# A gated-delta decoder layer on one core: the order of the start, and two slots between TensorE's results and VectorE's use of them in the last stage

## The edit

In the first stage, the gates' exponentials and logarithm and the first decay rows come ahead of the last four weight splits, which go in the order 9, 11, 8, 10 (`LATER`), two between decay rows and two in the first head steps. The reciprocal and the transpose for beta come behind the decay rows. The two sums of absolute values for the ternary weights wait for a load each; one is done while the gates' functions run, the other in head step 2; the zeroing of EN moves to head step 3. TensorE's projections wait for 8 splits instead of 12.

In the last stage the feed-forward work of TensorE, ScalarE and VectorE moves by one slot or more, so that VectorE uses a product of `weighted` two slots after it was issued instead of one. The row buffer XC gets a fourth copy. `keep_busy` runs 14 matmuls in each slot of group 0 and none in the others; before it ran 6 or 12 in six of the eight slots of every group. Left out of the diff are the new semaphore names and the places where only `i % 3` becomes `i % 4`.

```diff
--- before.py
+++ after.py
@@ -170,7 +170,7 @@
         HH = [WHF[:, 4096 + 1024 * n:5120 + 1024 * n].bitcast(F16).rearrange("p (f t) -> p f t", f=4) for n in range(2)]
         HL = [WHF[:, 6144 + 1024 * n:7168 + 1024 * n].bitcast(F16).rearrange("p (f t) -> p f t", f=4) for n in range(2)]
         H = [WOF[:, 2048 * n:2048 * n + 2048].rearrange("p (f t) -> p f t", f=4) for n in range(2)]
-        XC = [WOF[:, 4096 + 1024 * n:5120 + 1024 * n].rearrange("p (a e) -> p a e", e=E) for n in range(3)]
+        XC = [WOF[:, 4096 + 1024 * n:5120 + 1024 * n].rearrange("p (a e) -> p a e", e=E) for n in range(4)]
         VBS = [VB, scr(4096, 1152).rearrange("p (n g d) -> p n g d", g=2, d=9)]
         VTS = [XTF[:, 512 * n:512 * n + 512].rearrange("p (b c) -> p b c", c=CD) for n in range(2)]
         QT = [KQ[:, n] for n in range(2)]
...
@@ -259,6 +259,7 @@
         DECB = [BANK[0:2], BANK[5:7]]
         UNITS = G * NP
         FIRST = NP
+        LATER = (9, 11, 8, 10)
         AT_STEP = [1] * 6 + [2] * 11 + [0]
 
         def units_of(v, k):
@@ -321,7 +322,7 @@
                 if g == 4:
                     sp.dma_start(WRAW[0], w2).then_inc(S["ld_tern"], 16)
             sp.wait_ge(S["ln_step"], at(13 * G))
-            sp.dma_start(WRAW[1], w1).then_inc(S["ld_tern"], 16)
+            sp.dma_start(WRAW[1], w1).then_inc(S["ld_tern1"], 16)
             sp.wait_ge(S["gate_v"], at(6))
             sp.dma_start(BED, BET).then_inc(S["st_be"], 16)
             def store_eq(n):
@@ -489,13 +490,13 @@
                     sp.dma_start(VTS[s][64 * n:64 * n + 64], ctxR[i]).then_inc(S[f"ld_vt{s}"], 16)
 
             def rows(i):
-                s = i % 3
-                sp.wait_ge(S[f"st_out{s}"], at(16 * (i // 3)))
+                s = i % 4
+                sp.wait_ge(S[f"st_out{s}"], at(16 * (i // 4)))
                 sp.wait_ge(S["st_x1"], at(48 * (i + 1)))
                 sp.dma_start(XC[s], X1D[i]).then_inc(S[f"ld_y{s}"], 16)
 
             def result(i):
-                s = i % 3
+                s = i % 4
                 sp.wait_ge(S["x3_done"], at(2 * i + 2))
                 sp.dma_start(out[i], XC[s]).then_inc(S[f"st_out{s}"], 16)
 
...
@@ -534,6 +534,7 @@
                 if v is None and k[1] == NH + AHEAD - 1:
                     load_gram((0, 0))
                     store_inverses((0, 0))
+                    sp.wait_ge(S["zero_e"], at(2))
                     sp.wait_ge(S["st_le"], at(16))
                     load_inverses((0, 0))
                     store_norms((0, 0))
@@ -581,15 +582,18 @@
             keys(1)
             attended(1)
             rows(2)
+            rows(3)
+            keys(2)
+            attended(2)
             for i in range(G):
-                if i + 2 < G:
-                    keys(i + 2)
-                    attended(i + 2)
+                if i + 3 < G:
+                    keys(i + 3)
+                    attended(i + 3)
                 result(i)
-                if i + 3 < G:
-                    rows(i + 3)
-            for s in range(3):
-                sp.wait_ge(S[f"st_out{s}"], at(16 * ((G - s + 2) // 3)))
+                if i + 4 < G:
+                    rows(i + 4)
+            for s in range(4):
+                sp.wait_ge(S[f"st_out{s}"], at(16 * (G // 4)))
 
 
         @block.gpsimd
...
@@ -730,12 +734,11 @@
             zero_values(1)
             for i in range(G + 1):
                 live, last, following = i < G, i > 0, i + 1 < G
+                if following:
+                    rstd_rows(i + 1)
                 if last:
                     rstd_half(i - 1, 1)
                     two_parts(i - 1, 0)
-                if following:
-                    rstd_rows(i + 1)
-                if last:
                     biased(i - 1, 1)
                 if live:
                     rstd_half(i, 0)
@@ -767,8 +770,6 @@
                     act.wait_ge(S["tr_done"], at(2 * g + c + 1))
                     A_.activation(XB[:, s, c, :], PJ[2 * s + c][:, :], ACT.Copy).then_inc(S["xh_done"], 1)
                 split(g)
-            for n in range(8, 12):
-                split(n)
 
             act.wait_ge(S["z_done"], at(G))
             act.wait_ge(S["gate_v"], at(2))
@@ -786,7 +787,8 @@
                     ins = A_.activation(EQB[s][:, 8 * i:8 * i + 8, :], DECB[s][i][:, :].rearrange("p (h t) -> p h t", h=8), ACT.Exp)
                 ins.then_inc(S["dec_exp"], 1)
 
-            for n in range(FIRST):
+            for n, c in enumerate(LATER):
+                split(c)
                 exponents(n)
 
             def tap(h, b):
@@ -936,13 +938,13 @@
                     if live:
                         exponentials(i, u)
                         transposed(i, u)
-                    if u in (0, 4) and last:
+                    if u in (1, 5) and last:
                         gelus(i - 1, u // 4)
-                    if u == 2 and last:
+                    if u == 3 and last:
                         ffn_rows(i - 1, 1)
-                    if u == 5 and following:
+                    if u == 4 and following:
                         queries(i + 1)
-                    if u == 6 and live:
+                    if u == 7 and live:
                         ffn_rows(i, 0)
 
 
@@ -988,7 +990,7 @@
                 V_.tensor_copy(ZG[:, NP * g:NP * g + NP, :], BANK[4 + g % 2][:, 0:128].rearrange("p (a n) -> p a n", a=NP)).then_inc(S["z_done"], 1)
 
             def split(n):
-                dve.wait_ge(S["w_hi"], n + 1)
+                dve.wait_ge(S["w_hi"], (n if n < 8 else 8 + LATER.index(n)) + 1)
                 sl = slice((n % 4) * 2048, (n % 4 + 1) * 2048)
                 hi, lo = (WH[:, n // 4, sl], WL[:, n // 4, sl]) if n < 8 else [WOS[:, k].rearrange("p n e -> p (n e)")[:, sl] for k in range(2)]
                 V_.scalar_tensor_tensor(lo, SCR[:, sl], WS, hi, ALU.mult, ALU.subtract).then_inc(S["w_split"], 1)
@@ -1016,19 +1018,18 @@
             za = ZG[:, :, 0:16]
             V_.scalar_tensor_tensor(LTA, za, -1.0, za, ALU.mult, ALU.max).then_inc(S["gate_v"], 1)
             V_.tensor_scalar(LTM, za, 0.0, None, ALU.min).then_inc(S["gate_v"], 1)
-            for n in range(7, 12):
-                split(n)
+            split(7)
             dve.wait_ge(S["gate_s"], at(2))
             V_.tensor_scalar(GEX, GEX, 1.0, None, ALU.add).then_inc(S["gate_v"], 1)
-            dve.wait_ge(S["gate_v"], at(3))
-            V_.reciprocal(BEA.rearrange("p g h a -> p g a h"),
-                          GEX[:, 1].rearrange("p (g a) h -> p g a h", a=NP)).then_inc(S["gate_v"], 1)
+
+            def abs_sum(n):
+                dve.wait_ge(S[("ld_tern1", "ld_tern")[n]], 16)
+                V_.tensor_reduce(SMALL[:, n:n + 1], WRAW[1 - n], AX_X, ALU.add, apply_absolute_value=True).then_inc(S["tern_sum"], 1)
+
+            abs_sum(1)
             dve.wait_ge(S["gate_s"], at(3))
             V_.tensor_tensor(LA, LTM, LTA, ALU.subtract).then_inc(S["gate_v"], 1)
             dve.wait_ge(S["gate_v"], at(4))
-            V_.transpose(BET, BEA.rearrange("p g h a -> p (g h a)")).then_inc(S["gate_v"], 1)
-            dve.wait_ge(S["gate_v"], at(5))
-
             for s in range(2):
                 dve.wait_ge(S[f"st_xh{s}"], at(64))
 
@@ -1038,13 +1039,17 @@
                 V_.tensor_tensor(RHQ[n % 2], CST[:, C_MQ:C_MQ + 64][:, None, :].broadcast_to([P, NH, T]),
                                  LA[:, n, :][:, :, None].broadcast_to([P, NH, T]), ALU.mult).then_inc(S["rhq_done"], 1)
 
-            for n in range(FIRST + AT_STEP[0]):
+            decay_rows(0)
+            decay_rows(1)
+            split(LATER[0])
+            decay_rows(2)
+            split(LATER[1])
+            for n in range(3, FIRST + AT_STEP[0]):
                 decay_rows(n)
-            for u in range(2):
-                V_.memset(EN[u], 0.0).then_inc(S["zero_e"], 1)
-            dve.wait_ge(S["ld_tern"], 32)
-            for n in range(2):
-                V_.tensor_reduce(SMALL[:, n:n + 1], WRAW[1 - n], AX_X, ALU.add, apply_absolute_value=True).then_inc(S["tern_sum"], 1)
+            V_.reciprocal(BEA.rearrange("p g h a -> p g a h"),
+                          GEX[:, 1].rearrange("p (g a) h -> p g a h", a=NP)).then_inc(S["gate_v"], 1)
+            dve.wait_ge(S["gate_v"], at(5))
+            V_.transpose(BET, BEA.rearrange("p g h a -> p (g h a)")).then_inc(S["gate_v"], 1)
 
             def ternary_scales():
                 dve.wait_ge(S["tern_all"], 1)
@@ -1129,18 +1134,25 @@
                     decay_rows(n)
                 if k[1] == 14:
                     lane_scales((0, 0))
+                if k[1] in (0, 1):
+                    split(LATER[2 + k[1]])
                 if k[1] == 2:
+                    abs_sum(0)
+                if k[1] == 3:
+                    for u in range(2):
+                        V_.memset(EN[u], 0.0).then_inc(S["zero_e"], 1)
+                if k[1] == 4:
                     ternary_scales()
-                if k[1] in (3, 5):
-                    ternary(0, k[1] // 4)
```

(92 more changed lines are left out.)

## What the kernel has to compute

```python
def layer(x, ctx):
    n = layernorm(x)
    q, k, v = (silu(causal_conv4(n @ W) + b) for W in (Wq, Wk, Wv))   # 16 heads, DK 128, 256 values per head
    q, k = l2norm(q), l2norm(k)
    alpha, beta = sigmoid(n @ Wa), sigmoid(n @ Wb)                    # the gates
    for t in range(64):                                               # per sequence and head
        state = state * alpha[t]
        err = v[t] - state.T @ k[t]
        state = state + beta[t] * outer(k[t], err)
        o[t] = state.T @ q[t]
    x = x + o @ Wo
    n = layernorm(x)                                                  # 32 query heads of 8, 8 key heads
    x = x + attention(n, ctx, ctx)
    n = layernorm(x)
    return x + gelu(n @ ternary(w1).T + b1) @ ternary(w2).T + b2      # 1024 hidden
```

## The kernel as it stood

| what | value |
|---|---|
| time, median of 3 runs | 2223.04 us (2222.2 to 2226.51) |
| profiled execution's own time, its span | 2228.18 us, 2226.4 us |
| TensorE matmul (PE) busy | 2051.2 us, 92% |
| TensorE weight load (PEld) busy | 1305.6 us, 59% |
| VectorE (DVE) busy | 1842.1 us, 83% |
| ScalarE (ACT) busy | 1538.2 us, 69% |
| GpSimd (POOL) busy | 1026.1 us, 46% |
| mean granted TensorE clock | 0.988 |

### One profiled run, no edit

The page is one execution under the profiler, slowest core; times in us unless marked ns, Lnnn a source line. Parts: engine busy times, 40 slices in busy tenths (PEclk is TensorE's granted clock), DMA queues, the critical chain, the costliest instruction groups (busy, mean ns, idle before and its releaser), DMA issues.

```text
span 2226.4 us, 60471 instructions
## 1 busy us (share of the span) xinstructions
PE 2051.2 (92%) x23040; PEld 1305.6 (59%) x23040; DVE 1842.1 (83%) x2894; ACT 1538.2 (69%) x2881; POOL 1026.1 (46%) x1376
## 2 busy tenths in 40 slices
PE   2389899999999999999999999999998889999997
PEld 2234456565656656566666665656555567777776
DVE  6888898889989899888988888898976666777774
ACT  3488777777777777777777777777766635666664
POOL 1005765372836547292645628273564103334444
PEclk9999999999999999999999999999999969999999
DMA  7536524243233324323332432333242110111100
GB/s 279 203 121 195 167 73 106 79 104 95 74 93 90 98 77 109 96 73 93 94 93 80 104 93 75 95 89 95 64 108 82 42 42 9 42 48 37 37 22 20
DMA packets 360813, 199.90 MB, mean 90 GB/s; under 512 B 304336, under 2 KB 313296, under 8 KB 358608
## 3 DMA queue, kind: packets, MB, share of 16 engines
q1 hardware_dynamic: 360528, 196.04, 31.1%
HBM read 123.87 MB, written 72.09 MB: 88 GB/s over the span
## 4 chain that ended last, share of the span: by engine, by line
PE 70%; ACT 12%; DVE 7%; issue 6%; DMA 2%; POOL 1%; SPq 1%; ACTq 0%; POOLq 0%; DVEq 0%
PE PS L1344 22%; PE PS L1358 14%; PE PS L1422 5%; PE PS L1437 5%; ACT XN L829 4%; PE PS L1395 4%; ACT Y L806 3%; PE PS L1527 3%; DVE Y L1077 3%; PE PS L1560 3%; PE PS L1546 3%; PE PS L1379 2%; PE PS L1588 2%; PE PS L1598 2%; PE PS L1386 2%
## 5 line engine op out<-in xcount | busy, mean ns | idle before, releaser
L1077 DVE SCALAR_TENSOR_TENSOR Y<-PS,CW,Y 128x504 f32<-128x504 f32 (+2 forms) x1536 | 1114.2, 732 | 212.8 <-ACT Y L799 179.0
L1344 PE MATMUL PS<-XT,WH 128*128 128x512 f16 x2048 | 615.2, 382 | 5.9 <-DVE Y L1077 5.9
L799 ACT ACTIVATE Y<-PS,CW 128x512 f32<-128x512 f32 x512 | 394.0, 773 | 307.2 <-PE PS L1344 290.1
L1358 PE MATMUL PS<-WOS,XN 128*128 128x256 f16 x3072 | 377.4, 273 | 14.7 <-DVE XN L1092 13.6
L1344 PE MATMUL PS<-XT,WL 128*128 128x512 f16 x1024 | 389.1, 380 | 0.0
L1358 PEld LDWEIGHTS PS<-WOS,XN 128*128 128x128 f16 x3072 | 298.7, 98 | 108.9 <-DVE XN L1092 23.3
L619 POOL TENSOR_SCALAR KD<-SCR 128x32 f32<-128x32 f32 x16 | 5.2, 322 | 656.2 <-DMA SCR<-PGD 656.2
L644 POOL TENSOR_TENSOR SCR<-SCR 128x31 f32<-128x31 f32 (+15 forms) x496 | 288.0, 581 | 38.9
L1344 PEld LDWEIGHTS PS<-XT,WH 128*128 128x128 f16 x2048 | 168.8, 98 | 202.9 <-issue 34.1
L641 POOL TENSOR_TENSOR SCR<-SCR 128x31 f32<-128x31 f32 (+15 forms) x496 | 269.5, 543 | 38.9
L829 ACT ACTIVATE XN<-PS,KN 128x256 f32<-128x256 f32 x512 | 212.2, 465 | 17.4 <-PE PS L1358 17.4
(11 more groups left out here) (143 smaller groups left out, 2950.5 us busy)
## 6 DMA issues: line engine op xcount, KB each, us to landing
PGD<-SCR SPq DMA_DIRECT2D x128, 256.0 KB, 2.1
SCR<-PGD SPq DMA_DIRECT2D x128, 256.0 KB, 3.2
EQD<-XN SPq DMA_DIRECT2D x32, 512.0 KB, 2.6
SCR<-EQD SPq DMA_DIRECT2D x128, 128.0 KB, 2.7
SCR<-QND SPq DMA_DIRECT2D x128, 128.0 KB, 3.1
SCR<-in_wall SPq DMA_DIRECT2D x8, 1024.0 KB, 7.5
SCR<-PGD SPq DMA_DIRECT2D x64, 128.0 KB, 2.9
ED<-SCR SPq DMA_DIRECT2D x16, 512.0 KB, 2.9
```

Of the source, the lines that this page charges most:

```text
L799: A_.activation(Y[:, b, :], PJ[b][:, :], ACT.Identity, scale=CW[:, h[1] % NH, cw0 + 3:cw0 + 4], bias=CW[:, h[1] % NH, cw0 + 4:cw0 + 5]).th ...
L1077: V_.scalar_tensor_tensor(yv[:, :, m:T], pv[:, :, 0:T - m], CW[:, h[1] % NH, cw0 + 3 - m:cw0 + 4 - m], yv[:, :, m:T], ALU.mult, ALU.add).t ...
L1344: ins = mm(PJ[b][:, :], wt[:, c, w0:w0 + P], XT[:, g % 3, xi, :], start=(n == 0), stop=(n == 5))
L1358: ins = mm(VWB[:, E * i:E * i + E], VHL[:, vk, n, P * a:P * a + P], WOS[:, wk, 2 * (w[1] % NH) + n, :], start=(t == 0), stop=(t == 5))
```

## On the chip

Change in run time: -1.5%.

The changed kernel took 2186.94 us (median of four runs, 2180.21 to 2196.1) against 2224.78 us before: a ratio of 0.9845, 95% interval 0.9825 to 0.9866. It is 37.8 us faster; 2190 us had been forecast. The two profiled executions are 48.0 us apart in span, 10 us more than the medians, because the one of before (2228.18 us) lay above its median and the one of after (2180.21 us) was the fastest of its four.

The account below looks back on a forecast made before the run. TensorE was taken to bound the last stage, VectorE staying behind it. From 2223 us, minus 41 for seven groups, plus 4 (group 0), 3 (drain) and 1 (start), gave 2190 us, 8 times in 10 between 2168 and 2222 us.

Parts of the forecast that it names:

- Group length: Last stage, groups 1 to 7: 53.5 us each before, TensorE left with about 47.8 us; 7 x 5.9 = 41 us saved.
- Fills cost their time: Groups 1 to 7, line 1598: removing 48 filling matmuls at 0.118 us each saves 5.7 us per group.
- Two slots between result and use: Last stage's new slots: each result comes two steps before its use, counted as 0.2 us saved per group.
- The rival of the prediction, the lower clock: Groups 1 to 7: without fills, short TensorE waits lower clock to 1.2 GHz; 98 us lost, near 2290 us; slower 0.13.
- First group: Group 0: 112 fills instead of 48, 7.6 us, part hidden in waits; taken as 4 us lost.
- Drain: End of the kernel: the drain gets a slot longer, 3 us lost.
- Start: First stage: gates skip a 4.7 us wait, but beta's store moves later and ScalarE's third exponential waits; 1 us lost.

## Afterwards

### Why the prediction was right in its time and wrong in its reason

**The main cause.** The kernel became faster by 37.8 us (2224.78 to 2186.94) because the last stage's new slots changed TensorE's own order, so that work which must be done anyway stands where TensorE had to wait for ScalarE. Only with this order could the filling matmuls (the fills, issued by `keep_busy`, 48 in a group of 512 rows, 5.7 us of TensorE's time) go with profit: before, more than half of them stood in just these waits. At full clock a group went from 51.17 to 45.31 us. With the fills alone taken away and the old slots kept, the kernel took 2243.9 us, 1.03% more than before. With the new slots and again 48 fills in a group, at other places, it took 2191.6 us and a group 47.77 us, against 2224.2 us for the kernel before in the same comparison. So the new order by itself gives most of the gain. The start gives none: alone it took 1.0003 of the time before.

**Group length: right in kind, wrong in size.** The prediction said that four groups took 214 us, 53.5 each, with 41.4 us of VectorE's work. The stretch of 214 us held 4.18 groups; a group was 51.17 us long. It expected 47.8 us after, and they were 45.31. The difference, 5.9 us expected and 5.86 measured, was hit, but in part by luck: it was forecast as the fills' own time, and by themselves they bring 0.6 us in a half group.

**Fills cost their time: the step that failed.** The prediction priced 48 fills at 0.118 us each as pure cost and gave the new slots 0.2 us per group. With the fills alone gone, half a group at full clock was shorter by 0.6 us for 2.8 us of fills taken out. In the old order, the transposes that followed a block of feed-forward matmuls waited for ScalarE's gelus to leave the two buffers that both use. With the fills gone this wait was 1.90 us; before, twelve fills of 1.42 us and 0.48 us of idle time had made up exactly these 1.90 us. Six more of the 24 fills stood in a wait for ScalarE's exponentials. In the new order the 1.98 us of weighting, TensorE's products of the exponentials with the values, stand behind that block. The test of this is a pair of kernels in which TensorE's order differs only in that weighting and transposes are exchanged in the even slots: with the weighting first, 2159.5 us and no such wait; with the transposes first, the 1.90 us are back and the time is 2216.4 us. Some 25 of the 56.9 us between them are wait, the others go with a lower clock.

**Two slots between result and use.** The prediction read VectorE's idle time for TensorE's results (26.3 and 16.8 us over the 214 us) as something that two slots of distance would shorten. It did not matter: no instruction of VectorE stood in the chain there, and with VectorE's use alone put back to one slot behind the product the kernel took 2185.6 us, the same as the changed one, with a group 0.55 us longer. What the new slots are worth is their effect on TensorE's own order.

**The rival of the prediction, the lower clock.** It was named as the way to a slower kernel, 98 us of loss. It does happen, at a smaller size. The changed kernel's profiled run has two stretches at 1.2 GHz, which cost 4.8 and 4.3 us, and its runs spread over 16 us. With 24 fills per group set into TensorE's waits the granted clock was 1.00 through all groups, the group kept its length (45.32 us), the time fell to 2171.7 us and the spread to 0.7 us. So the idle times, 0.74 us in five of a group's eight slots, let the clock go here, and this cost the changed kernel some 15 us at its median. The Trainium skill, page "TensorE: Matmul & The Clock Gate", section "A second HAM failure mode: psum-queue depth-cycling", tells of a kernel whose TensorE idles briefly between groups of matmuls and whose clock goes up and down for it. The traces here agree: 2186.9 us with the short idle times, 2171.7 us with fills in them. With the fills gone and the old slots kept, waits up to 1.90 us, the clock fell in nearly every group; by an estimate from that trace it cost some 30 us and made that kernel slower than the one before.

**First group.** The prediction added 4 us for 112 fills in place of 48. With the 48 put back, the stretch from the last projection of the heads to the first feed-forward matmul was 3.9 us shorter (58.4 against 62.3 us); the time, 2184.1 us, lies within the changed kernel's spread. So the cost was as said. In the profiled pair this stretch is 8 us shorter after the change, not longer; but 6.6 us of that came also with the start changed alone and no line of the last stage touched. The profiled run before had a long stretch of half clock there.

**Drain.** Expected 3 us longer, measured 6.6 us shorter in the profiled pair. A likely reason, not tested by itself: one slot fewer of the last live group is left behind the last feed-forward half that runs beside it.

**Start.** Expected 1 us lost; the start alone measured 1.0003 of the time before, no difference. The mechanism was as said: the projections begin 9.4 us earlier (105.4 to 96.0 us), then ScalarE waits for a store that stands behind beta's, and 1.4 us are left at the last projection. With the start of before and only the last stage changed the kernel took 2185.3 us, the whole gain.

The sum was right to 3 us, then, and that is partly luck. The groups came out near the 41 us forecast (37.7 us at full clock over 6.5 of them) for another reason than the one given, and two errors offset each other in part: the clock, some 15 us lost and none forecast, and the drain, 9.6 us better than said. The range and the direction held.

### What to carry to other kernels

Before pricing a filler or a removed instruction by its duration, look at what the engine does right behind it. If an idle piece follows, filler and idle piece may be one wait, and removing the filler then only lengthens the idle piece, as it did here; a filler with no idle piece behind it can still just cover a wait (six of 24 here), so the test is to take it out alone. To remove such a wait, put work that must be done anyway between the last use of a shared buffer and the next, and test it by exchanging two neighbours in that one engine's order. Filling matmuls were worth keeping where they are shorter than the wait they stand in: 24 of them in a group cost nothing and bought 15 us and a steady time.

### What the runs showed that was not expected

- TensorE, which in a group at full clock was idle for 4.2 us in all, in pieces of 0.74 us and less, still fell to 1.2 GHz in some groups. With the waits filled, the granted clock was 1.00 in every stretch of the groups.
- Fewer instructions made the kernel slower: 272 matmuls less, and 2243.9 us against 2220.8 us before in the same comparison.
- The kernel with the transposes moved ahead of the second feed-forward matmuls in the odd slots is 27 us faster than the changed one and does without fills: 2159.5 us, and 2159.3 us with eight fills per group. Its TensorE is busy 19.5 of 20 us in the stretch shown, and the spread is 5 us.
